# Masking three of eight turned score units on VectorE in a narrow cross-attention, and reciprocals ahead of maxima in self-attention

## The diff under test

In `cross0`, units 0, 3 and 6 of the eight no longer get `mask_product`. TensorE writes their four score matmuls alone, VectorE adds the mask (from `mraw`, in SBUF) to the whole bank and writes the sum to a new SBUF tile `hidden_b` (two buffers), and ScalarE takes the exponential from there. `scoreB` has three banks instead of two, and `mraw` four buffers instead of two. The other five units go as before. In `self`, `invert` moves ahead of the same unit's maxima in VectorE's order. Nothing of `cross1` changes.

```diff
--- before.py
+++ after.py
@@ -265,7 +265,7 @@
         expT = sb("expT", [P, 4, G * S])
         stats = sb("stats", [P, 2, 6])
         scoreA = [bank("scoreA0"), bank("scoreA1")]
-        scoreB = [bank("scoreB0"), bank("scoreB1")]
+        scoreB = [bank(f"scoreB{i}") for i in range(3 if masked else 2)]
         frontb, outb = bank("frontb"), bank("outb")
         if own:
             sumb, spreadb = bank("sumb"), bank("spreadb")
@@ -281,13 +281,14 @@
             onT = sb("onT", [P, 2, S])
         if masked:
             mask_q = sb("mask_q", [P, LANES, 2, S])
-            mraw = sb("mraw", [P, 2, 2, S])
+            mraw = sb("mraw", [P, 4, 2, S])
             mask = sb("mask", [P, LANES, 2, 2, S], F32R)
+            hidden_b = sb("hidden_b", [P, 2, G, S])
         ln = {k: sem(k) for k in ["var_ready", "root_ready", "chain"]}
         key_rows, query_rows = sem("key_rows"), sem("query_rows")
         vals_set, tables_set = sem("vals_set"), sem("tables_set")
         ones_rows = several("ones_rows", LANES)
-        ctx_loaded, mask_loaded = several("ctx_loaded", 4), several("mask_loaded", 2)
+        ctx_loaded, mask_loaded = several("ctx_loaded", 4), several("mask_loaded", 4)
         mask_q_loaded = several("mask_q_loaded", LANES)
         stacked = several("stacked", LANES)
         m_rows = [several("m_rows_first", 2), several("m_rows_second", 2)]
@@ -301,7 +302,12 @@
         recip_done, norm_done, spread_done = sem("recip_done"), sem("norm_done"), sem("spread_done")
         nat_ready, onT_psum, onT_ready, y_ready, upd = (
             sem("nat_ready"), sem("onT_psum"), sem("onT_ready"), sem("y_ready"), sem("upd"))
-        mask_high, mask_split = sem("mask_high"), sem("mask_split")
+        mask_high, mask_split, b_masked = sem("mask_high"), sem("mask_split"), sem("b_masked")
+
+        ON_DVE = (0, 3, 6) if masked else ()
+        on_dve = lambda i: i % 8 in ON_DVE
+        masked_to = lambda i: len(ON_DVE) * (i // 8) + sum(k <= i % 8 for k in ON_DVE)
+        b_emptied = lambda i: (b_masked, masked_to(i)) if on_dve(i) else (exp_done, i + 1)
 
         scratch = a["stack_scratch"]
         STACKED = 16 * (7 if kind == "cross1" else 6)
@@ -404,9 +410,10 @@
                     load_ctx(t + 1)
                 n = t - 1
                 if masked and has(n):
-                    if has(n - 2):
-                        sp.wait_ge(mask_split, n - 1)
-                    sp.dma_start(mraw[:, n % 2], a["mask_k"][:, 2 * n:2 * n + 2, :]).then_inc(mask_loaded[n % 2], 16)
+                    if has(n - 4):
+                        sp.wait_ge(b_masked, len(ON_DVE) * (n - 3))
+                        sp.wait_ge(mask_split, n - 3)
+                    sp.dma_start(mraw[:, n % 4], a["mask_k"][:, 2 * n:2 * n + 2, :]).then_inc(mask_loaded[n % 4], 16)
                     if has(n - LANES):
                         sp.wait_ge(max_done, MAXES * (n - LANES + 1))
                     sp.dma_start(mask_q[:, n % LANES], a["mask_q"][:, 2 * n:2 * n + 2, :]).then_inc(
@@ -499,7 +506,7 @@
                     n = t - 2
                     if u == 7 and masked and has(n):
                         pool.wait_ge(mask_high, n + 1)
-                        pool.tensor_tensor(mask[:, n % LANES, 1], mraw[:, n % 2], mask[:, n % LANES, 0].bitcast(F32),
+                        pool.tensor_tensor(mask[:, n % LANES, 1], mraw[:, n % 4], mask[:, n % LANES, 0].bitcast(F32),
                                            ALU.subtract).then_inc(mask_split, 1)
 
         @block.scalar
@@ -548,10 +555,15 @@
                     e, j = second(t, u)
                     if has(e):
                         i = 8 * e + j
-                        act.wait_ge(b_ready, i + 1)
+                        if on_dve(i):
+                            act.wait_ge(b_masked, masked_to(i))
+                            scored = hidden_b[:, masked_to(i) % 2].rearrange("p h q -> p (h q)")
+                        else:
+                            act.wait_ge(b_ready, i + 1)
+                            scored = scoreB[i % len(scoreB)][:]
                         if i >= 4:
                             act.wait_ge(pv_done, i - 3)
-                        act.activation(expT[:, j % 4, :], scoreB[j % 2][:], ACT.Exp).then_inc(exp_done, 1)
+                        act.activation(expT[:, j % 4, :], scored, ACT.Exp).then_inc(exp_done, 1)
                     if u == 0 and masked and has(t - 6):
                         copy_onT(t - 6, 1)
                     if u == 0 and has(t - 3):
@@ -589,10 +601,10 @@
                         copy_onT(t - 5, 0)
                     n = t - 2
                     if u == 5 and masked and has(n):
-                        act.wait_ge(mask_loaded[n % 2], 16 * (n // 2 + 1))
+                        act.wait_ge(mask_loaded[n % 4], 16 * (n // 4 + 1))
                         if has(n - LANES):
                             act.wait_ge(b_ready, 8 * (n - LANES + 1))
-                        act.copy(mask[:, n % LANES, 0], mraw[:, n % 2]).then_inc(mask_high, 1)
+                        act.copy(mask[:, n % LANES, 0], mraw[:, n % 4]).then_inc(mask_high, 1)
                     if u == 6 and has(t - 3):
                         copy_turned_max(t - 3, 0)
                     if u == 7 and has(t - 4):
@@ -646,6 +658,10 @@
 
             for t in range(STEPS):
                 for u in range(8):
+                    if own and u == 3 and has(t - 5):
+                        invert(t - 5, 1)
+                    if own and u == 7 and has(t - 4):
+                        invert(t - 4, 0)
                     k = t - 3
                     if has(k):
                         b, g = u // 4, u % 4
@@ -663,6 +679,17 @@
                             for i in range(G):
                                 dve.tensor_tensor_reduce(seen[:, (8 * k + u) % 3, i, :], scoreA[u % 2][:, i * S:(i + 1) * S], hidden, -1.0, 3e38,
                                                          ALU.add, ALU.min, to[:, i:i + 1]).then_inc(max_done, 1)
+                    e, j = second(t, u)
+                    i = 8 * e + j
+                    if has(e) and on_dve(i):
+                        dve.wait_ge(b_ready, i + 1)
+                        if j == 0:
+                            dve.wait_ge(mask_loaded[e % 4], 16 * (e // 4 + 1))
+                        if masked_to(i) > 2:
+                            last = next(k for k in range(i - 1, -1, -1) if on_dve(k) and masked_to(k) == masked_to(i) - 2)
+                            dve.wait_ge(exp_done, last + 1)
+                        dve.tensor_tensor(hidden_b[:, masked_to(i) % 2], scoreB[i % 3][:].rearrange("p (h q) -> p h q", h=G),
+                                          mraw[:, e % 4, j // 4:j // 4 + 1, :].to_broadcast([P, G, S]), ALU.add).then_inc(b_masked, 1)
                     if u == 1 and masked and has(t - 6):
                         dve.wait_ge(y_ready, t - 5)
                         update(t - 6, endb[:, W2:2 * W2].rearrange("p (b d) -> p b d", b=2))
@@ -685,12 +712,8 @@
                     if own:
                         if u == 1 and has(t - 5):
                             normalise(t - 5, 0)
-                        if u == 3 and has(t - 5):
-                            invert(t - 5, 1)
                         if u == 5 and has(t - 5):
                             normalise(t - 5, 1)
-                        if u == 7 and has(t - 4):
-                            invert(t - 4, 0)
                     if cross and has(t - 5):
                         if u == 3:
                             natural(t - 5, 0)
@@ -717,7 +740,7 @@
 
             def scores(out, stationary, moving, rows, n, j, ready):
                 b, g = j // 4, j % 4
-                alone = not (masked and ready is b_ready)
+                alone = not (masked and ready is b_ready) or on_dve(8 * n + j)
                 for i in range(G):
                     h = head(g, i)
                     mm = pe.matmul(out[:, i * S:(i + 1) * S], stationary[0:rows, n % LANES, h, b * S:(b + 1) * S],
@@ -739,11 +762,12 @@
                     pe.wait_ge(mask_split, n + 1)
                 if j % 4 == 0:
                     pe.wait_ge(m_rows[j // 4][n % 2], 16 * (n // 2 + 1))
-                if 8 * n + j >= 2:
-                    pe.wait_ge(exp_done, 8 * n + j - 1)
-                if masked:
-                    mask_product(scoreB[j % 2], n, j // 4)
-                scores(scoreB[j % 2], ks, qs, ROWS_B, n, j, b_ready)
+                i, banks = 8 * n + j, len(scoreB)
+                if i >= banks:
+                    pe.wait_ge(*b_emptied(i - banks))
+                if masked and not on_dve(i):
+                    mask_product(scoreB[i % banks], n, j // 4)
+                scores(scoreB[i % banks], ks, qs, ROWS_B, n, j, b_ready)
 
             def weigh(n, j):
                 b, g = j // 4, j % 4
```

## The program it belongs to

```python
def _L0_attn_ref(x, Wk, bk, Wv, bv, Wf, bf):          # self-attention
    Q = _split_heads(x, H)                            # head width 8, values 32
    K = _split_heads(x @ Wk + bk, H)
    V = _split_heads(x @ Wv + bv, H)
    scores = jnp.einsum('bhqd,bhkd->bhqk', Q, K) + causal_mask
    attn = jax.nn.softmax(scores, axis=-1)
    o = jnp.einsum('bhqk,bhkd->bhqd', attn, V)
    return x + gelu(o) @ Wf + bf

def _L0_xattn_ref(query_input, source_input, bias, wq, wk, wv, wo):
    q = einsum(query_input, wq) * HEAD_DIM ** (-0.5)
    k = einsum(source_input, wk); v = einsum(source_input, wv)
    logits = jnp.einsum('btnh,bfnh->bnft', k, q) + bias    # bias: B x 1 x S x S, per sequence
    weights = jax.nn.softmax(logits, axis=-1)
    attn = jnp.einsum('bnft,btnh->bfnh', weights, v)
    return jnp.einsum('bfnh,nhd->bfd', attn, wo)

x = x + _L0_attn_ref(_layernorm(x), ...)
x = x + _L0_xattn_ref(_layernorm(x), ctx_1024, mask_Bx1xSxS2_ff0, ...)
# then: butterfly ffn, rotary attention, second cross-attention (mask B x 1 x 1 x S), mixture of experts
```

## The kernel as it stood

| what | value |
| --- | --- |
| median of three runs (lowest, highest) | 1865.52 us (1858.88, 1866.08) |
| profiled execution: time, span | 1866.5 us, 1864.8 us |
| busy over the span: PE, DVE, ACT, POOL | 1484.5, 1227.9, 899.4, 822.8 us |
| mean granted TensorE clock | 0.926 of full speed |
| `cross0`, 385 to 635 us: PE, DVE, ACT, POOL busy | 229.59, 153.53, 126.41, 82.34 us; granted clock 0.96 |
| `self`, 60 to 320 us: PE, DVE, ACT, POOL busy | 210.63, 168.80, 132.01, 164.67 us; granted clock 0.99 |
| `mask_product` matmuls (L716), 385 to 635 us | 256, busy 92.56 us |
| `self`: PE waits at `weigh` (L761) for VectorE's `inv` (L625) | 32.3 us in 29 waits |
| `cross0`, 385 to 635 us: VectorE waits at its maxima (L664) for `scoreA` | 80.9 us in 83 waits |

### Its profile

The page is one execution under the profiler, slowest core; times in us unless marked ns, Lnnn a source line. Parts: engine busy times, 40 slices in busy tenths (PEclk is TensorE's granted clock), DMA queues, the critical chain, the costliest instruction groups (busy, mean ns, idle before and its releaser), DMA issues. The chain is left out here.

```text
span 1864.8 us, 45411 instructions
## 1 busy us (share of the span) xinstructions
PE 1484.5 (80%) x14956; PEld 1217.7 (65%) x14956; DVE 1227.9 (66%) x4509; ACT 899.4 (48%) x2675; POOL 822.8 (44%) x1234
## 2 busy tenths in 40 slices
PE   1688887769999601958999999999998488865998
PEld 0466666646666401947888788888886266655998
DVE  5566764656666498656667766676664557665777
ACT  1455554535554311414666656655667256653332
POOL 3867753163332174135555555555554645513000
PEclk9999999869999855989999999999999589995999
DMA  4333220044443152000000000000000344410000
GB/s 108 110 88 88 85 82 5 15 135 124 118 119 93 53 167 81 1 1 1 1 2 1 0 0 0 0 0 0 0 1 1 83 127 133 131 50 0 15 14 17
DMA packets 80647, 95.58 MB, mean 51 GB/s; under 512 B 12030, under 2 KB 71646, under 8 KB 75112
## 3 DMA queue, kind: packets, MB, share of 16 engines
q1 hardware_dynamic: 79048, 88.58, 16.7%
q10 hardware_dynamic: 1440, 4.98, 0.8%
HBM read 71.07 MB, written 21.00 MB: 49 GB/s over the span
## 5 line engine op out<-in xcount | busy, mean ns | idle before, releaser
L1222 POOL TENSOR_TENSOR rot_kz<-rot_cosp,rot_sinp 64x256 f32<-64x256 f32 x256 | 195.8, 765 | 256.2 <-DVE rot_sinp L1315 246.6
L554 ACT ACTIVATE cross_expT<-cross_scoreB 128x512 f32<-128x512 f32 x256 | 151.7, 598 | 126.9 <-PE cross_scoreB L723 125.3
L1263 ACT ACTIVATE rot_probs<-rot_score,rot_negmax 128x128 f32<-128x128 f32 x512 | 181.3, 368 | 52.1 <-DVE rot_negmax L1323 51.8
L664 DVE CUSTOM_DVE_ANT_0 cross_seen<-cross_scoreA,cross_mask_q 128x128 bf16<-128x128 f32 x512 | 116.9, 286 | 81.0 <-PE cross_scoreA L723 80.9
L664 DVE CUSTOM_DVE_ANT_0 self_seen<-self_scoreA,v_causal 128x128 bf16<-128x128 f32 x512 | 113.9, 282 | 85.3 <-PE self_scoreA L723 85.3
L1255 ACT COPY rot_pT<-rot_turn 128x512 f32<-128x512 f32 x128 | 75.2, 587 | 184.4 <-PE rot_turn L1400 182.9
L1315 DVE SCALAR_TENSOR_TENSOR rot_cosp<-rot_q,v_L_attn_bq,v_rope_cos 128x256 f32<-128x256 f32 x128 | 61.8, 483 | 134.5 <-PE rot_k L918 130.8
L1232 POOL TENSOR_TENSOR rot_probs<-rot_probs,rot_inv 128x512 f32<-128x512 f32 x128 | 133.5, 1043 | 28.5 <-DVE rot_inv L1338 17.6
L657 DVE TENSOR_REDUCE cross_negmax<-cross_scoreA 128x4 f32<-128x512 f32 x128 | 87.6, 689 | 70.0 <-PE cross_scoreA L723 68.2
L1391 PE MATMUL rot_score<-rot_kz,rot_qT 128*128 128x256 f32 x512 | 132.3, 381 | 0.0
L723 PE MATMUL cross_scoreA<-cross_ks,cross_qs 125*128 125x128 bf16 x1024 | 104.8, 228 | 34.5 <-DMA cross_ks<-mask_scratch 23.2
(11 more groups left out here) (309 smaller groups left out, 4668.0 us busy)
## 6 DMA issues: line engine op xcount, KB each, us to landing
stack_scratch<-cross_part SPq DMA_DIRECT2D x32, 384.0 KB, 5.1
cross_qs<-stack_scratch SPq DMA_DIRECT2D x64, 192.0 KB
cross_ks<-stack_scratch SPq DMA_DIRECT2D x64, 192.0 KB
stack_scratch<-self_part SPq DMA_DIRECT2D x16, 384.0 KB, 4.8
self_qs<-stack_scratch SPq DMA_DIRECT2D x32, 192.0 KB
self_ks<-stack_scratch SPq DMA_DIRECT2D x32, 192.0 KB
bf_w_up<-in_L_ffn_up_weights SPq DMA_DIRECT2D x9, 512.0 KB, 4.0
bf_w_down<-in_L_ffn_down_weights ACTq DMA_DIRECT2D x9, 512.0 KB, 4.2
```

Source lines behind the costliest of these rows:

```text
L554: act.activation(expT[:, j % 4, :], scoreB[j % 2][:], ACT.Exp).then_inc(exp_done, 1)
L664: dve.tensor_tensor_reduce(seen[:, (8 * k + u) % 3, i, :], scoreA[u % 2][:, i * S:(i + 1) * S], hidden, -1.0, 3e38, ALU.add, ALU.min, to[: ...
L1222: pool.tensor_tensor(kz[r, q, k, :, i, :], cosp[r, k % 2, 1, :].rearrange("p (b t) -> p b t", b=2), sinp[r, k % 2, 1, :].rearrange("p (b t ...
L1263: act.activation(probs[:, k % 4, i * S:(i + 1) * S], scoreb[k % 2][:, i * S:(i + 1) * S], ACT.Exp, bias=negmax[:, k % 4, i:i + 1], accum_o ...
```

## A guess before measuring

TensorE, busy 93.09 of 100 us, was taken to bound the first cross-attention. Saving 26 us less 4 taken back gave 22, plus 9 in self-attention: 1865.5 - 31 = 1834 us, range 1817 to 1856.

## On the chip

Slower: a run takes 1.4% more time than it did.

The changed kernel took 1890.55 us (median of 4 runs, 1887.77 to 1895.12), the kernel before 1865.8 us beside it: a ratio of 1.0143, 95% interval [1.0112, 1.0175]. It is slower by 1.4%.

A forecast was written before the change was run, and what follows sets the result against it.

The forecast's parts named there:

- The mask product: First cross-attention: dropping it from three of eight units frees TensorE 3 x 16 x 0.55 = 26 us.
- The price of the addition: First cross-attention: 48 VectorE additions add 33 us to VectorE, still behind TensorE; 4 us taken back for delayed maxima and exponential.
- The rival in the forecast: First cross-attention: near-full VectorE delays maxima, 33 us eat both gains, 1865 to 1875 us; within 0.5%: 0.10, slower: 0.04.
- The reciprocals: Self-attention: moved ahead of the maxima, about half of 32.3 us of waits stays, now for GpSimd; 9 us gained.

## Looking back

### Why the prediction was wrong

The forecast was faster, 1834 us with a range of 1817 to 1856; the changed kernel took 1890.55 us. The main cause of the loss is the rotary stage, which the forecast did not look at: it took 32.3 us more, as the change moved VectorE's code. But that was not the only step to fail. With the code moved to a harmless place the changed kernel took 1859.67 us against 1864.15 before, a gain of 4.5 us where 31 were forecast, and still outside the range.

- **A stage whose code did not change was taken as fixed.** The forecast summed the two edited stages alone. The change adds 95 instructions to VectorE's program (counted in the programs), and the loop of rotary attention, further on and not edited, took 663.7 us instead of 631.4. The loop has six iterations and so five jumps back. VectorE's waits at them grew from 2.7 to 26.5 us in total; TensorE's waits for VectorE there rose by 20.8 us, from 9.6 to 30.4; and TensorE came back from the pauses at half its clock (granted clock 0.50, the 1.2 GHz level, from 1004 to 1008 us behind a pause of 4.35 us; 1.00 before it), so its busy time for the same matmuls rose by 11.6 us, from 596.60 to 608.15. With 95 idle memsets on VectorE and nothing else changed, the kernel before took 1895.32 us instead of 1864.15, and its rotary stage 660.5 instead of 631.4; with 64 such memsets more, the changed kernel took 1859.67, and its rotary stage 631.2. This shows that the place of the code makes the loss. That the wait is a fetch of code is not shown so directly: it is read from the code queue, which carried 36 packets in the loop instead of 11, five for each jump back, where before it carried none over four of the five jumps. The Trainium skill (Runtime: NRT & Kernel Launch, section Instruction fetch mechanics) says that most engines, TensorE apart, hold two blocks of 256 instructions and that a taken branch whose target lies outside them forces a DMA fetch. By that rule the 290 instructions of the loop (counted in the program) fit in two blocks from most starting places and reach over three from 33 of 256, an estimate from the page's figure. The runs agree: moving VectorE's code by 0, 61 or 159 instructions was free, by 95 dear. They do not show the size of the blocks, nor at which place of its block the loop starts.
- **The mask product was worth less than its time on TensorE.** The forecast took 0.55 us for each of 48 products, 26 us, as a gain of the stage, since TensorE was busy 93%. With the product gone from three units and no addition in its place, TensorE worked 20.3 us less over 15 of the stage's 16 steps (0.45 us for each of 45 products), but the steps were only 12.3 us shorter, and the stage 13.5 us: 8.0 us turned into waits of TensorE, nearly all for ScalarE's copies. Behind TensorE's 93% another chain stood close. This term was over-sized by a factor of two. (The forecast also took a step as 15.1 us. The 15 steps took 209.3 us, 13.95 each; the sum did not use it.)
- **The price of the addition was taken from the wrong engine.** The forecast asked whether VectorE would become full, and took back 4 us. It did not become full (150 of 219 us). But the addition stands on the way from the turned scores to the exponential: behind four maxima on VectorE's queue, while the exponential holds up all that follows it on ScalarE's queue, which runs in order. In one unit traced (from 507 us) ScalarE idled 1.64 us for the addition and its copy of the outputs came late; over the 15 steps it idled 59.6 us for additions, and TensorE waited 24.6 us for those copies instead of 0.7. With the additions made at the same place but not waited for, the 15 steps took 197.3 us; waited for, 219.1. So about 22 us were due where 4 had been taken back, and the stage went from 277.9 to 288.2 us instead of falling. The forecast had named the later exponential, and put it and the delayed maxima together at 4 us.
- **The rival in the forecast had the right direction by the wrong mechanism.** It held that a full VectorE would hold up the maxima, giving 1865 to 1875 us. With the additions made but not waited for, VectorE was busy 150 of 197 us and the steps were no longer than without any addition (197.0 us): it held up nothing.
- **The reciprocals were right, and somewhat under-sized.** The forecast gave 9 us for taking them ahead of the maxima, with GpSimd's cut as the next wait. TensorE's 32.3 us of waits for them vanished, somewhat under half came back (its wait for GpSimd's cut rose from 1.1 to 7.2 us, that for ScalarE's copy of the outputs from 1.0 to 8.6), and the stage ended 13.3 us earlier. Alone, the move of the reciprocals gave 1850.95 us, a ratio of 0.993 [0.9908, 0.9951]: with the edit of the first cross-attention left out, the kernel would have been faster than with it.

The sum for the profiled executions: -13.3 (self-attention) + 10.3 (first cross-attention) + 32.3 (rotary stage) - 4.5 (second cross-attention and router) - 0.3 (the rest) = +24.5 us. The -4.5 us is not explained: that part took between 266.8 and 271.3 us in every kernel that ran, in no order that the edits explain. Whether the third bank of turned scores did anything by itself was not tried.

### What to carry to other kernels

When an edit changes how many instructions an engine has ahead of a loop, compare that engine's unexplained waits at the loop's jumps back, before and after, prior to judging the edit: here 31 us of 1890 hung on 64 idle instructions, against 4.5 us that the two edits gave by themselves. Moving work from a nearly full engine to a freer one pays only by what the next chain allows, so trace the path of the moved result: if an in-order engine has to wait for it, everything behind it in that engine's queue waits too (here about 22 us). And take the freed engine's next waits off the gain first, even at 93% busy.

### What the runs showed of the hardware

A jump back in VectorE's rotary loop took 0.54 us of idle time in one placement of the code and 5.3 us in another, with five more packets on the code queue per jump (25 packets and 0.20 MB for five jumps). The granted clock of TensorE was still 1.00 in the stretch of one such pause (1000 to 1002 us) and 0.50 from 1004 to 1008 us, after the work had begun again at 1003.14; at the second jump it read 0.79 already in the last 2 us of the pause (1082.81 to 1084.81), and behind each of the five pauses it read 0.50 for at least 2 us. So the stalls cost more than their own length: the stage became 32.3 us longer for 23.8 us of added waits on VectorE. For TensorE that was 20.8 us more of idle time and 11.6 us more of busy time. An addition over 128x512 elements took VectorE 0.69 us from PSUM and from SBUF alike.
